# A three-way weight split moved from GpSimd to ScalarE and VectorE, and 16 unread matmuls in TensorE's wait for the scan

## The edit

`STAGE_E` becomes 8, so a stage holds 8 experts, and there are two stages: one at the end of `h_all`, one in a new tile. In each of units 0 to 3 two stages (16 experts) are loaded. ScalarE makes the three casts of each and VectorE the two subtractions, at fixed places in their order of steps; the last subtraction and the last cast of a unit's weights fall into the next unit. GpSimd splits nothing any more, and `ROOT_UNITS` begins at 1 in place of 2. `keep_warm` also runs in unit 1, with 16 matmuls in place of 7 before the wait for the scan and 4 in place of 2 behind it.

```diff
-STAGE_E = 16
+STAGE_E = 8
...
-        moe_w1f = h_all[:, TH:, :].rearrange("p t d -> p (t d)")[:, 0:STAGE_E * HID2]
+        w1_stage = sb("w1_stage", [P, STAGE_E * HID2])
+        moe_w1f = [h_all[:, HALVES * TH - 2 * T:, :].rearrange("p t d -> p (t d)"), w1_stage[:, :]]
...
-        ROOT_UNITS = range(2, LAST)
+        ROOT_UNITS = range(1, LAST)
+        SPLIT_UNITS = range(EX // STAGE_E // 2)
...  (sync: two stages a unit, once the last casts of the unit before are done)
+            for u in SPLIT_UNITS:
+                for b in range(2):
+                    if u:
+                        sp.wait_ge(w1_cast, 2 * PARTS * u - 1 + b)
...  (gpsimd)
-            for c in range(EX // STAGE_E):
-                pool.wait_ge(w1_loaded, 32 * (c + 1))
-                for part in range(PARTS):
-                    dst = moe_w1[:, part, c * STAGE_E:(c + 1) * STAGE_E, :].rearrange("p e n -> p (e n)")
-                    pool.tensor_copy(dst, moe_w1f).then_inc(split_step, 1)
...
-                        pool.tensor_tensor(moe_w1f, moe_w1f, dst, ALU.subtract).then_inc(split_step, 1)
...  (scalar)
-                if q.n * T == TH:
-                    act.wait_ge(split_step, EX // STAGE_E * (2 * PARTS - 1))
+                if q.n == SEQS - 2:
+                    act.wait_ge(w1_cast, PARTS * (EX // STAGE_E))
...
+            def weights_cast(u, part):
+                for b in range(2):
+                    if part == 0:
+                        act.wait_ge(w1_loaded[b], 32 * (u + 1))
+                    else:
+                        act.wait_ge(w1_rest, 2 * (PARTS - 1) * u + 2 * (part - 1) + b + 1)
+                    act.activation(moe_w1[:, part, (2 * u + b) * STAGE_E:(2 * u + b + 1) * STAGE_E, :].rearrange("p e n -> p (e n)"), moe_w1f[b], ACT.Copy).then_inc(w1_cast, 1)
...
                     silu1(prev)
+                if prev.n in SPLIT_UNITS:
+                    weights_cast(prev.n, 2)
                 if front:
                     exponentials(q, 3, earlier=back)
...
                     tanh(q.after())
+                if q.n in SPLIT_UNITS:
+                    weights_cast(q.n, 0)
                 if front:
                     evacuate(q, 1)
...
                     gate_exp(q)
+                if q.n in SPLIT_UNITS:
+                    weights_cast(q.n, 1)
                 if pre:
                     evacuate(q.after(), 0)
...  (tensor)
-                    keep_warm(7 if q.n + 1 in ROOT_UNITS else 2)
+                    keep_warm(16 if q.n + 1 in ROOT_UNITS else 2)
                 pe.wait_ge(scan_done, q + 1)
...
-                    keep_warm(2 if q.n + 1 in ROOT_UNITS else 12)
+                    keep_warm(4 if q.n + 1 in ROOT_UNITS else 12)
...
-                    ssm_out(prev, front and q.n > 1, pre)
+                    ssm_out(prev, front, pre)
...  (vector)
+            def weights_rest(u, part):
+                for b in range(2):
+                    dve.wait_ge(w1_cast, 2 * PARTS * u + 2 * part + b + 1)
+                    dve.tensor_tensor(moe_w1f[b], moe_w1f[b], moe_w1[:, part, (2 * u + b) * STAGE_E:(2 * u + b + 1) * STAGE_E, :].rearrange("p e n -> p (e n)"), ALU.subtract).then_inc(w1_rest, 1)
...
                     one_hot(q.after())
+                if prev.n in SPLIT_UNITS:
+                    weights_rest(prev.n, 1)
                 if back:
                     convolution(prev)
...
                         first_norm(q.after())
+                if q.n in SPLIT_UNITS:
+                    weights_rest(q.n, 0)
                 if front:
                     gate_maximum(q)
```

More of the change, by code:

```diff
@@ L252, in lm_tower @@
         yb_mm, yb_ready = sem("yb_mm"), sem("yb_ready")
-        w1_loaded, w1_split, b2_loaded, split_step = sem("w1_loaded"), sem("w1_split"), sem("b2_loaded"), sem("split_step")
+        w1_loaded = [sem(f"w1_loaded{k}") for k in range(2)]
+        w1_cast, w1_rest, b2_loaded = sem("w1_cast"), sem("w1_rest"), sem("b2_loaded")
         out_ready, out_stored = sem("out_ready"), sem("out_stored")
@@ L401, in _ @@
             sp.dma_start(moe_w2[:, :, :], a["L1_ffn_W2"].rearrange("e k n -> k e n")).then_inc(moe_loaded, 16)
-            for c in range(EX // STAGE_E):
[L403 to L411, removed]
+            for u in SPLIT_UNITS:
+                for b in range(2):
+                    if u:
+                        sp.wait_ge(w1_cast, 2 * PARTS * u - 1 + b)
+                    c = 2 * u + b
+                    w = a["L1_ffn_W1"][c * STAGE_E:(c + 1) * STAGE_E].rearrange("e k n -> k e n")
+                    for k in range(2):
+                        sp.dma_start(moe_w1f[b][k * D:(k + 1) * D, :].rearrange("p (e n) -> p e n", n=HID2), w).then_inc(w1_loaded[b], 16)
+                for n in (2, 3) if u == 0 else (u + 3,):
+                    next_idx(n)
+            next_idx(LAST)
             sp.wait_ge(hot_ready, SEQS)
@@ L483, in _ @@
             pool.tensor_tensor(ssm_bn[:, 5:6], ssm_bn[:, 4:5], ssm_bn[:, 3:4], ALU.pow).then_inc(bn_rstd, 1)
-            at = 0
-            for c in range(EX // STAGE_E):
-                pool.wait_ge(w1_loaded, 32 * (c + 1))
-                for part in range(PARTS):
-                    dst = moe_w1[:, part, c * STAGE_E:(c + 1) * STAGE_E, :].rearrange("p e n -> p (e n)")
-                    pool.tensor_copy(dst, moe_w1f).then_inc(split_step, 1)
-                    at += 1
-                    pool.wait_ge(split_step, at)
-                    if part < PARTS - 1:
-                        pool.tensor_tensor(moe_w1f, moe_w1f, dst, ALU.subtract).then_inc(split_step, 1)
-                        at += 1
-                        pool.wait_ge(split_step, at)
-                pool.sem_inc(w1_split, 1)
             for n in range(len(ROOT_UNITS)):
@@ L948, in _ @@
             pe.wait_ge(moe_loaded, 16)
-            pe.wait_ge(w1_split, EX // STAGE_E)
+            pe.wait_ge(w1_cast, PARTS * (EX // STAGE_E))
             def up_projection(half, g, es):
@@ L1278, in unit @@
                 if back:
-                    layernorm(2, prev, (lambda: top_values(prev.before())) if pool_roots else None)
+                    layernorm(2, prev, (lambda: top_values(prev.before()) if prev.n else None) if pool_roots else None)
                 if back and 0 < prev.n != LAST - 1:
```

## What the kernel has to compute

```python
h = tanh(concat(emb1[x // 128], emb2[x % 128]) @ W.T + b)
h = h + attention(layernorm(h))             # softmax(h h^T / 8) h
h = h + ffn(layernorm(h))                   # 64 -> 256, gelu, best of 8 experts
h = h + ssm(layernorm(h))                   # 64 -> 128, silu, 5 taps, silu, scan, 128 -> 64
# layernorm(h) goes to 64 experts, the two best of each token:
y = relu(xf @ W1[e] + b1[e]) @ W2[e] + b2[e]    # W1 is 64 x 64 x 128
h = h + sum(gate * y)
```

## Baseline

| | |
|---|---|
| median of 3 runs | 930.98 us (922.45 to 931.21) |
| profiled execution | 930.35 us, span 928.6 us |
| TensorE busy / VectorE / ScalarE / GpSimd | 643.4 / 584.4 / 322.6 / 347.5 us |
| mean granted TensorE clock | 0.831 of full speed |

### Profiler output for the unedited kernel

How to read it: one execution, slowest core, us unless ns; L and a number is a source line. 1 busy time by engine, 2 the same in 40 slices (tenths; PEclk the granted TensorE clock), 3 DMA queues, 4 the chain that set the end, 5 groups by cost and what they waited for, 6 DMA issues and landing times.

```text
span 928.6 us, 13939 instructions
## 1 busy us (share of the span) xinstructions
PE 643.4 (69%) x4014; PEld 390.4 (42%) x4014; DVE 584.4 (63%) x1565; ACT 322.6 (35%) x745; POOL 347.5 (37%) x313
## 2 busy tenths in 40 slices
PE   2768936989989989899893479433499979980000
PEld 1334333455355454553551144131487767760000
DVE  4478799887888878878868967868722212233211
ACT  1531702554543735546421343112144434430000
POOL 1036662001010020010100277730277767757774
PEclk9988956997999979979976779755599989995555
DMA  4963230000000000000000030010155455542121
GB/s 116 376 123 68 46 68 0 1 24 1 17 8 1 23 1 1 1 1 1 1 1 0 6 114 28 26 34 0 32 129 130 119 113 129 130 112 68 37 48 29
DMA packets 80764, 50.18 MB, mean 54 GB/s; under 512 B 54592, under 2 KB 73408, under 8 KB 79552
## 3 DMA queue, kind: packets, MB, share of 16 engines
q1 hardware_dynamic: 70640, 40.84, 17.0%
q0 software_dynamic: 8192, 8.40, 3.9%
q10 hardware_dynamic: 1872, 0.15, 0.2%
HBM read 17.87 MB, written 23.10 MB: 44 GB/s over the span
## 4 chain that ended last, share of the span: by engine, by line
PE 55%; DVE 23%; issue 7%; POOL 7%; ACT 5%; DMA 2%; DVEq 0%; SPq 0%; POOLq 0%; ACTq 0%
PE wide L820 12%; PE wide L720 8%; PE outp L966 7%; POOL idx_all L524 7%; PE outp L751 5%; PE outp L809 3%; PE wide L741 3%; PE wide L743 3%; PE trp L709 2%; PE outp L863 2%; DVE ht L1206 2%; ACT xt L553 2%; PE trp L953 2%; PE trp L789 2%; DVE gst L1214 2%
## 5 line engine op out<-in xcount | busy, mean ns | idle before, releaser
L512 POOL DMA_INDIRECT xs_dram<-xn_all,x_rows x128 | 128.6, 1005 | 150.5 <-DVEq L1372 112.1
L502 POOL TENSOR_TENSOR stat<-stat,neg_half 128x8 f32<-128x8 f32 x20 | 32.7, 1637 | 289.2 <-DVEq L1087 289.2
L820 PE MATMUL wide<-ffn_wd,ht 128*128 128x512 f32 x256 | 130.8, 653 | 1.4 <-DVEq L1187 1.4
L1418 DVE TENSOR_TENSOR ering<-outp,idx_all 128x64 f32<-128x64 f32 x256 | 39.5, 217 | 127.1 <-PE outp L966 102.5
L677 ACT ACTIVATE ht<-wide,moe_b 128x128 f32<-128x128 f32 x256 | 73.0, 368 | 115.0 <-PE wide L720 105.3
L553 ACT ACTIVATE xt<-trp 128x512 f16<-128x512 f16 (+1 forms) x56 | 34.2, 655 | 191.1 <-PE trp L709 191.1
L720 PE MATMUL wide<-ering,moe_w 128*128 128x128 f16 x768 | 83.2, 232 | 0.2
L709 PE MATMUL trp<-ident,xs 128*128 128x128 f16 x384 | 34.4, 247 | 64.7 <-DVEq L1116 35.7
L966 PE MATMUL outp<-moe_w,ht 128*128 x512 | 71.5, 285 | 9.2 <-DVEq L1408 8.4
L720 PEld LDWEIGHTS wide<-ering,moe_w 128*128 x768 | 66.3, 101 | 20.6 <-issue 2.7
L524 POOL DMA_INDIRECT idx_all<-ys_dram,y_rows x64 | 64.0, 1000 | 26.5 <-issue 19.2
(11 more groups left out here) (215 smaller groups left out, 1211.8 us busy)
## 6 DMA issues: line engine op xcount, KB each, us to landing
xs_dram<-xn_all SPq DMA_DIRECT2D x8, 1024.0 KB, 10.8
ys_dram<-ering SPq DMA_DIRECT2D x64, 128.0 KB
idx_all<-idx_dram SPq DMA_DIRECT2D x8, 512.0 KB, 5.7
h_all<-in_L_ffn_W SPq DMA_DIRECT2D x8, 512.0 KB, 7.4
xs_dram<-xn_all,x_rows POOLq DMA_INDIRECT x128
idx_all<-in_L_ffn_b SPq DMA_DIRECT2D x1, 2048.0 KB
out<-h_all SPq DMA_DIRECT2D x8, 256.0 KB, 2.6
ering<-xs_dram SPq DMA_TRANSPOSE x64
```

The source lines that it names most:

```text
L512: pool.indirect_dma_start(out=xs_dram[half][:, :], out_offset=bass.IndirectOffsetOnAxis(ap=x_rows[half][:, k, t:t + 1], axis=0), in_=xn_al ...
L820: last = pe.matmul(wide[t % 4][:, :], ht[:, parity(q), c, t * P:(t + 1) * P], ffn_wd[:, c, :, :].rearrange("p d e -> p (d e)"), start=(c = ...
```

## Forecast, written ahead of the run

The prediction took VectorE to be on the chain in units 0 and 1, slowed whenever GpSimd splits weights. Its terms summed as 931 - 25 + 6 - 5 = 907 us, 8 in 10 between 893 and 920.

## Timing with the edit

The edit saved 3.0% of the run time.

The changed kernel takes 900.33 us (median of 4 runs, 895.40 to 904.03) against 928.31 us. The ratio is 0.9703, with a 95% interval of 0.9621 to 0.9785. Some executions of a kernel run in a slower state: medians here are of all runs, ratios and intervals of the fast ones unless the text says otherwise, so the two can differ. The profiled execution took 904.03 us, its span is 902.2 us.

A forecast was written before the change was run, and what follows sets the result against it.

The forecast's parts named there:

- The two long periods fall to about 120 us, 25 us less: From unit 0's context step to unit 2's: two periods fall from 145.5 to about 120 us, their share of the split included.
- slow layernorm in unit 0: VectorE layernorm steps in unit 0, slowed while GpSimd splits weights: about 10 us was to go.
- slow convolution in unit 1: VectorE convolution steps in unit 1, slowed while GpSimd splits weights: 7 us was to go.
- three square roots: Square roots on VectorE in unit 1, listed among what goes, without a size of their own.
- small steps: Small steps in the same stretches of units 0 and 1, listed as more that goes, without a size.
- 2 us a unit for the last casts, 6 us over units 2 to 4: Last pair of casts stands before attention's last four exponentials, which TensorE needs: 2 us a unit, 6 us charged.
- 5 us gain from the unread matmuls over units 2 to 6: 16 matmuls nearly fill a wait of about 2.1 us a unit, clock 0.97 for 0.92; four lengthen the chain: 5 us gain.
- the first term: The 25 us taken off for the two long periods between unit 0's and unit 2's context steps.
- the last term: The 5 us gain taken for the unread matmuls over units 2 to 6.
- The forecast's way to be slower: Every cast and subtraction lengthens the chain (26 + 22 us), only 25 us come back: about 954 us; slower by over 1%: 0.03.

## Looking back

### Why the forecast of 907 us held, and which of its terms did not

**The main cause.** While GpSimd split the weights, its instructions stalled VectorE, which is on the chain in units 0 and 1. Two pairs of layernorm steps took 5.49 and 6.24 us there, and with GpSimd's work gone such a pair takes about 0.75 us. A period runs from one unit's VectorE step that scales the attention sums to the next unit's; the first two fell from 145.5 to 121.5 us, 24.0 of 26.4 us between the two profiled spans. Putting twelve casts and eight subtractions of the same size back on GpSimd, on data that nobody reads, in a kernel where only the split had been moved, cost 25.4 us (942.70 against 917.27 us) and brought the same steps back to 5.48 and 6.31 us. Leaving the split out altogether, with nothing moved, gave 907.48 us, some 7.3 us of that, by estimate, a delay by the fills which that kernel has GpSimd make in its place. So it is the overlap in time with GpSimd's instructions, and neither the split's place in the order nor its data. With no split at all the two periods take 118.4 us, so the stalls cost some 27 us there; the move alone brings them to 127.4 us and the whole kernel from 929.59 to 917.27, 12.3 us; the split now takes time on ScalarE and VectorE. The second cause of the 28 us is the unread matmuls, 8 to 12.5 us by themselves.

It is a stall until the other instruction ends, not a sharing: pairs of VectorE steps with two inputs in SBUF end 0.3 us behind GpSimd's subtraction, while reductions beside a GpSimd cast keep their 0.73 us and products with one input in PSUM keep 1.28 us a pair (at 85.44 us of the kernel before, with GpSimd subtracting from 85.74 us on). A step of 8 elements with a scalar, which has one input, was stalled by a cast too (1.01 us in place of 0.17). The Trainium skill, "SBUF — State Buffer", § Who interferes with whom, gives this rule: the two engines share a pair of ports that is locked for a whole instruction, VectorE with two SBUF inputs meets it against a GpSimd instruction that reads SBUF, and a reduction never does. The trace agrees, with 6.31 us against 0.75 for the first and 0.73 against 0.74 for the second.

**"The two long periods fall to about 120 us, 25 us less."** Right: 121.5 us. But the two items that it gave a price, slow layernorm in unit 0 and slow convolution in unit 1, come to about 17 us; three square roots and "small steps" had none, and a second set of stalled layernorm steps in unit 1 (5.47 and 6.30 us) was not in its list. And the term held three things together. With only the split moved the two periods take 127.4 us, 18.1 us less. The other 6 us come with the square roots of unit 1 on GpSimd and unread matmuls in unit 1: with those two added, and still 7 matmuls, they take 121.7 us. No run takes these two apart.

**"2 us a unit for the last casts, 6 us over units 2 to 4."** Right in mechanism and near in size. VectorE's last subtractions (1.23 and 1.15 us, forecast 1.37) and ScalarE's last casts stand before the last exponentials; the stretch from the end of a unit to the next context sums went from 17.6 to 19.9 us, 2.4 us a unit (in one unit to 21.6 us). The casts and subtractions at the other two places do not stand in the chain of these units; in unit 0 the first cast does, at 60.88 us, behind the load of its weights.

**"5 us gain from the unread matmuls over units 2 to 6."** Too small. Alone on the kernel before they gave a ratio of 0.9913, 8 us, or 12.5 us by medians (915.78 against 928.32). The forecast counted a clock of 0.97 in place of 0.92, 2 to 3 us a period. Between the profiled runs the four periods from unit 2's context step on gave 7 us (240.5 against 247.5), three of them at 0.97 or 1.00; one stayed at 0.92. In the changed kernel one of these periods fell to 0.92 and 65.8 us, and in a second profiled run of it two other periods fell to 0.92 (65.8 and 63.5 us). So the matmuls raise the clock in most units, not in all. The stretch behind unit 6 was 98.3 us at a granted clock of 0.81 with the 16 matmuls alone and 105.0 us at 0.76 in the kernel before, but the changed kernel took 103.7 us at 0.77 with 16 and the kernel with no split 99.3 us at 0.81 with 7, so that difference is not shown to be theirs. The forecast was right that the four behind the scan stand in the chain, but their 0.86 us a unit at the higher clock is what the two of the kernel before took at the lower (0.85 us in unit 3).

**The sum.** 931 - 25 + 6 - 5 = 907 us against 900.3 us measured (903.5 us in a second set). That it came out this close is in part luck: the first term's list lacked a stalled set of steps, and unread matmuls in unit 1, which the forecast did not count, may have helped there, while the last term was too small. By themselves the split gives 12.3 us (917.27 against 929.59) and the matmuls 8 to 12.5, and all parts together 25 to 28 by the medians; the rest, up to 8 us, is of the size of the spread of the runs, and the roots and unread matmuls of unit 1, which no run takes alone, are in it. The forecast's way to be slower, in which every cast and subtraction lengthens the chain (954 us), did not come: of 48 us of new casts and subtractions (the forecast's figures) only some 9 us show in the first two periods of the kernel with only the split moved, and 2.4 us a unit behind them.

What stays open: why the granted clock falls in one unit and not in the next, and why the changed kernel with 7 unread matmuls in place of 16 comes out at 903 us in one run and at 919 in another. No long run of it was profiled.

### What to carry to other kernels

Before giving GpSimd idle time some work, look at what VectorE does in the same stretch: a step of 0.4 us with both inputs in SBUF that meets a 4 us GpSimd instruction took 4.3 us here, and it shows in the rows as one line with two mean times in different units. Work on VectorE itself can be cheaper than on an idle GpSimd, here 2.4 us of subtractions a place against stalls of 5 and 6 us. When a forecast bundles several parts in one term, run the parts alone: this sum came out near with one term that held three causes and another that was too small. And before a gain in one period is put down to a change, look whether a kernel without the change has it too.

### What the runs showed of the hardware that was not expected

A GpSimd fill, which reads nothing, also stalls VectorE: in the kernel with no split, three fills of 128x8192 bf16 in a row (20.65 us) held one step of 64 elements for 19.45 us, where the step behind it, of the same size, took 0.26 us, and the step did not get in between two of the fills. The steps just before it, of 1 to 8 elements, took 0.16 us although the first fill had begun at 30.04 us.

The spread of one program's times can go with TensorE's clock: in the changed kernel with 7 unread matmuls six runs went from 902.93 to 919.22 us, and the mean granted clock from 0.851 to 0.830 between those two. It does not always: in the kernel before with 16 unread matmuls the run of 918.13 us had 0.852 and the one of 913.78 us 0.842.
